# Cross attention outputs in four 32-column tiles, and query spreads in a ring of four slots made by two engines

## What was changed

The values are weighed by pairs of heads: eight products a unit, each of 32 columns of V and ones, in four column tiles of TensorE. The whole result (128 x 256) is copied, turned in two transposes, and divided from the turned tile, where each head's own columns are picked; the mask and the gather are gone. The spreads of the cross attentions lie in four slots. VectorE makes those of even units, GpSimd those of odd ones, each up to four units ahead.

```diff
     def make(self, eng, u):
         shape = [P, 2, HV, S]
-        after(eng, self.used, self.used_base + u - 1)
-        eng.tensor_tensor(self.ring[:, u % 2], f32(self.source[:, :, u * S:u * S + S])...
+        after(eng, self.used, self.used_base + u + 1 - len(self.slots))
+        eng.tensor_tensor(self.slot(u), f32(self.source[:, :, u * S:u * S + S])...
...
+        self.slots = [ring[:, i] for ring in (core.shared.Qh, core.shared.Ql) for i in range(2)]
...
-            after(pe, self.own_ready, u0 + u)
-            for g in range(G):
-                n = H // G * S
-                op = pe.matmul(c.bank67[64 * (g % 2):64 * (g % 2) + 64, 0, n * (g // 2):n * (g // 2) + n],
-                               self.kv.V[:, u, g, :], b["Pr"][:, u % 2, n * g:n * g + n], start=True, stop=True)
+            after(pe, self.e_ready, u0 + u)
+            for p in range(PAIRS):
+                at, r = 2 * PW * (p % TILES), p // TILES
+                op = pe.matmul(c.bank67[at:at + 2 * PW, 0, P * r:P * r + P], self.kv.V[:, u, p, :],
+                               b["Pr"][:, u % 2, P * p:P * p + P], start=True, stop=True)
             op.then_inc(self.pv_done, 1)
...
-            pe.transpose(c.bank67[:, 1, 0:P], b["turned"][:, u % 2, :], con["ident"][:, :]).then_inc(self.e_turned, 1)
+            for r in range(2):
+                op = pe.transpose(c.bank67[:, 1, P * r:P * r + P], b["turned"][:, u % 2, r, :], con["ident"][:, :])
+            op.then_inc(self.e_turned, 1)
...
+    def spread_ahead(self, eng, u):
+
+        eng.wait_ge(self.lo_ready, 2 * self.n + u // (B // 2) + 1)
+        after(eng, self.q16_ready, self.u0 + u + 1 - len(self.slots))
+        self.spread.make(eng, u)
+
     def gpsimd(self, pool, after_unit, between=lambda: None):
...
         for u in range(B):
             if u == 0:
                 self.spread.wait(pool, 0)
-                spread(1)
+                self.spread_ahead(pool, 1)
+                self.spread_ahead(pool, 3)
                 between()
-            if u + 2 < B:
-                spread(u + 2)
+            if u % 2 == 1 and u + 4 < B:
+                self.spread_ahead(pool, u + 4)
...
-        def own_columns(u):
+        def keep_outputs(u):
 
             dve.wait_ge(self.pv_done, u0 + u + 1)
...
-        def gather_columns(u):
...
+            dve.tensor_copy(b["turned"][:, u % 2], c.bank67[:, 0, 0:2 * P].rearrange("p (r n) -> p r n", r=2))\
+               .then_inc(self.e_ready, 1)
...
         maxima(0)
+        self.spread_ahead(dve, 2)
         between()
         for u in range(B):
             turned_maxima(u)
-            if u >= 2:
-                gather_columns(u - 2)
             if u >= 3:
                 outputs(u - 3)
             if u + 1 < B:
...
             if u > 0:
-                own_columns(u - 1)
-        gather_columns(B - 2)
+                keep_outputs(u - 1)
+            if u % 2 == 0 and u + 4 < B:
+                self.spread_ahead(dve, u + 4)
         outputs(B - 3)
-        own_columns(B - 1)
-        gather_columns(B - 1)
+        keep_outputs(B - 1)
         outputs(B - 2)
         outputs(B - 1)
```

More of the change, by code:

```diff
@@ L35 @@
 PER = CK // SK
-G = 4
 PAIRS = H // 2
 HV = H // 2
-GW = D // G
+PW = 2 * DH
+TILES = P // (2 * PW)
 VW = 2 * DH + 1
@@ L91, in mask_constants @@
     heads = [rows % 64 // DH == h for h in range(HV)]
-    groups = [rows % GW // DH == j for j in range(H // G)]
     batches = [rows // 64 == b for b in range(2)]
-    masks = np.stack(heads + groups + batches + [batches[b] for b in range(2) for _ in range(H)], axis=1)
+    masks = np.stack(heads + batches + [batches[b] for b in range(2) for _ in range(H)], axis=1)
     centre = np.tile(np.eye(S) - 1.0 / S, (2, 1))
@@ L100 @@
 N_SELECT = SELECT_MAX + L0_E
-N_MASKS = HV + H // G + 2 + 2 * H + S
+N_MASKS = HV + 2 + 2 * H + S
 def after(eng, sem, count):
@@ L297, in vector_values @@
         dve.wait_ge(self.v_done, self.base + k + 1)
-        dve.tensor_tensor(self.V[:, k * PER:k * PER + PER, :, 0:GW],
-                          self.core.bank45[:, k, :].rearrange("p (b g d) -> p b g d", b=PER, d=GW),
-                          cols(self.bv_all.rearrange("p (g d) -> p g d", d=GW), 1, PER),
+        dve.tensor_tensor(self.V[:, k * PER:k * PER + PER, :, 0:PW],
+                          self.core.bank45[:, k, :].rearrange("p (b g d) -> p b g d", b=PER, d=PW),
+                          cols(self.bv_all.rearrange("p (g d) -> p g d", d=PW), 1, PER),
                           ALU.add).then_inc(self.v_stored, 1)
@@ L339, with __init__, slot @@
 class Spread:
-    def __init__(self, core, done, base, used_base, source, ring, head_mask):
-        self.source, self.ring, self.head_mask = source, ring, head_mask
-        self.done, self.base, self.used, self.used_base = core.sem(done), base, core.sem("spread_used"), used_base
+    def __init__(self, core, done, base, used_base, source, slots, head_mask):
+        self.source, self.slots, self.head_mask = source, slots, head_mask
+        self.done, self.base = (core.sem(done + "_even"), core.sem(done + "_odd")), base // 2
+        self.used, self.used_base = core.sem("spread_used"), used_base
+    def slot(self, u):
+        return self.slots[u % len(self.slots)]
     def make(self, eng, u):
         shape = [P, 2, HV, S]
-        after(eng, self.used, self.used_base + u - 1)
-        eng.tensor_tensor(self.ring[:, u % 2], f32(self.source[:, :, u * S:u * S + S]).unsqueeze(2).broadcast_to(shape),
-                          self.head_mask.unsqueeze(1).unsqueeze(3).broadcast_to(shape), ALU.mult).then_inc(self.done, 1)
+        after(eng, self.used, self.used_base + u + 1 - len(self.slots))
+        eng.tensor_tensor(self.slot(u), f32(self.source[:, :, u * S:u * S + S]).unsqueeze(2).broadcast_to(shape),
+                          self.head_mask.unsqueeze(1).unsqueeze(3).broadcast_to(shape), ALU.mult)\
+            .then_inc(self.done[u % 2], 1)
     def wait(self, eng, u):
-        eng.wait_ge(self.done, self.base + u + 1)
+        eng.wait_ge(self.done[u % 2], self.base + u // 2 + 1)
     def moving(self, u, v):
-        return self.ring[:, u % 2, v].rearrange("p h q -> p (h q)")
+        return self.slot(u)[:, v].rearrange("p h q -> p (h q)")
 class CrossAttention:
@@ L374, in __init__ @@
             core.att = dict(Pr=core.shared.Pr, mneg=core.sb("mneg", [P, 2, P]), mt=core.sb("mt", [P, 2, 2 * S], BF16),
-                            rec=core.sb("rec", [P, 2, 2, H // G]), own=core.sb("att_own", [P, 2, H // G, S]),
-                            turned=core.sb("att_turned", [P, 2, 2 * S]), Q16=core.sb("Q16", [P, 2, 2, HV * S], BF16))
+                            rec=core.sb("rec", [P, 2, PAIRS]), turned=core.sb("att_turned", [P, 2, 2, P]), Q16=core.sb("Q16", [P, 2, 2, HV * S], BF16))
         self.buf = core.att
-        self.spread = Spread(core, "spread_hi", self.u0, self.u0, Q, core.shared.Qh, con["head_mask"])
+        self.slots = [ring[:, i] for ring in (core.shared.Qh, core.shared.Ql) for i in range(2)]
+        self.spread = Spread(core, "spread_hi", self.u0, self.u0, Q, self.slots, con["head_mask"])
         self.projected, self.hi_ready, self.lo_ready = core.sem("q_projected"), core.sem("q_hi"), core.sem("q_lo")
         (self.q16_ready, self.mp_done, self.mneg_ready, self.mt_done, self.mt_ready, self.addm_done, self.exp_done,
-         self.pv_done, self.own_ready, self.e_ready, self.e_turned, self.den_step, self.o_done) = (
+         self.pv_done, self.e_ready, self.e_turned, self.den_step, self.o_done) = (
             core.sem("att_" + s) for s in ("q16_ready", "mp_done", "mneg_ready", "mt_done", "mt_ready", "addm_done",
-                                           "exp_done", "pv_done", "own_ready", "e_ready", "e_turned", "den_step",
+                                           "exp_done", "pv_done", "e_ready", "e_turned", "den_step",
                                            "o_done"))
@@ L511, in copy_queries @@
                 op = act.activation(b["Q16"][rows, u % 2, v, :],
-                                    f32(self.spread.ring[rows, u % 2, v]).rearrange("p h q -> p (h q)"), ACT.Copy)
+                                    f32(self.spread.slot(u)[rows, v]).rearrange("p h q -> p (h q)"), ACT.Copy)
             op.then_inc(self.q16_ready, 1)
@@ L560, in turned_maxima @@
             dve.tensor_copy(b["mt"][:, u % 2, :], c.bank01[:, 0, 0:P]).then_inc(self.mt_ready, 1)
-        def own_columns(u):
+        def keep_outputs(u):
             dve.wait_ge(self.pv_done, u0 + u + 1)
[L565 to L569, removed]
-        def gather_columns(u):
-            dve.wait_ge(self.own_ready, u0 + u + 1)
             after(dve, self.e_turned, u0 + u - 1)
-            dve.tensor_reduce(b["turned"][:, u % 2, :].rearrange("p (g q) -> p g q", g=2),
-                              b["own"][:, :, :, :].rearrange("p g h q -> p g q h"), AX.X, ALU.add).then_inc(self.e_ready, 1)
```

(29 more changed lines are left out.)

## The computation

```python
x = x + L0_xattn(layernorm(x), ctx)       # 16 heads of 8 columns
x = x + L0_attn(layernorm(x)); x = x + L0_ffn(layernorm(x))
x = x + L1_xattn(layernorm(x), ctx, mask)
x = x + L1_attn(layernorm(x)); x = x + L1_ffn(layernorm(x))

def xattn(q, k, v):                       # after the projections and the split in heads
    scores = einsum('bhqd,bhkd->bhqk', q, k) / sqrt(8)
    attn = softmax(scores)
    return einsum('bhqk,bhkd->bhqd', attn, v)   # then @ Wo.T + bo
```

## Baseline

| what | value |
|---|---|
| median of three runs | 280.38 us |
| the profiled execution's own time, and its span | 276.92 us, 275.1 us |
| busy share of the span: PE, DVE, ACT, POOL | 86%, 74%, 51%, 39% |
| window 18 to 46 us (first attention): busy PE, DVE, ACT, POOL | 22.49, 22.14, 19.08, 16.98 of 28 us |
| window 155 to 180 us (second): busy PE, DVE, ACT, POOL | 21.91, 22.54, 18.40, 17.71 of 25 us |
| granted clock in these windows | 0.94, 1.00 |
| starts of GpSimd's spreads in the second attention | 163.40, 167.12, 170.78 us |
| DVE in the second window, mean of one: maxima, mask, gather | 1.23, 0.69, 1.06 us |

### One profiled run, no edit

How to read it: one execution, slowest core, us unless ns; L and a number is a source line. 1 busy time by engine, 2 the same in 40 slices (tenths; PEclk the granted TensorE clock), 3 DMA queues, 4 the chain that set the end, 5 groups by cost and what they waited for, 6 DMA issues and landing times.

```text
span 275.1 us, 3965 instructions; the slowest of 8 cores (270.9 to 275.1 us)
## 1 busy us (share of the span) xinstructions
PE 235.3 (86%) x1357; PEld 150.0 (55%) x1357; DVE 203.3 (74%) x473; ACT 139.3 (51%) x238; POOL 107.9 (39%) x89
## 2 busy tenths in 40 slices
PE   6776998868878986899889888988978979999993
PEld 2444655435435444678444556644547836888861
DVE  7455799974785586897554699978797658888882
ACT  2385587522825523779345477733441216555541
POOL 3128276496072266071042579354960310000000
PEclk9599799999999999999997999999997999999998
DMA  5860000330003000000000003141000000000001
GB/s 135 267 219 0 2 1 4 93 116 0 2 1 116 2 0 0 0 0 2 0 1 1 0 18 102 59 132 41 0 0 2 0 0 2 0 1 0 4 0 38
DMA packets 5156, 9.37 MB, mean 34 GB/s; under 512 B 1168, under 2 KB 2576, under 8 KB 5136
## 3 DMA queue, kind: packets, MB, share of 16 engines
q1 hardware_dynamic: 5136, 9.11, 11.4%
HBM read 8.85 MB, written 0.26 MB: 33 GB/s over the span
## 4 chain that ended last, share of the span: by engine, by line
PE 41%; DVE 23%; POOL 13%; ACT 10%; issue 8%; DMA 3%; SPq 1%; POOLq 0%; DVEq 0%; ACTq 0%
PE bank L1019 6%; PE bank L1023 6%; POOL work_b L351 5%; PE bank L133 3%; POOL moe_l L1530 3%; PE bank L1037 3%; PE bank L469 3%; DMA columns<-in_columns 3%; ACT work_a L524 2%; PE bank L1039 2%; PE bank L1038 2%; DVE work_b L1129 2%; POOL work_c L351 2%; DVE stats L192 2%; DVE att_turned L575 2%
## 5 line engine op out<-in xcount | busy, mean ns | idle before, releaser
L133 PE MATMUL bank<-busy 128*128 128x512 bf16 x199 | 51.9, 398 | 3.1 <-DVE x L677 2.1
L351 POOL TENSOR_TENSOR work_b<-Q,masks 128x1024 fp32r<-128x1024 f32 x14 | 26.6, 1903 | 19.9 <-PE bank L449 13.8
L1530 POOL TENSOR_TENSOR moe_l<-raw,moe_h 128x768 fp32r<-128x768 f32 (+1 forms) x15 | 26.7, 1783 | 19.0 <-ACT moe_h L1525 19.0
L133 PEld LDWEIGHTS bank<-busy 128*128 128x128 bf16 x199 | 19.3, 105 | 24.0 <-issue 6.3
L208 POOL TENSOR_TENSOR rstd<-ve,power 128x2 f32<-128x2 f32 x16 | 11.2, 711 | 47.3 <-DVE ve L186 47.2
L511 ACT ACTIVATE Q<-work_b 64x512 bf16<-64x512 f32 x32 | 20.1, 628 | 18.7 <-POOL work_b L351 17.1
L1088 ACT ACTIVATE work_a<-bank 128x512 f32<-128x512 f32 (+1 forms) x29 | 17.2, 597 | 19.4 <-PE bank L1019 19.3
L553 DVE TENSOR_REDUCE mneg<-bank 128x8 f32<-128x1024 f32 x16 | 19.6, 1224 | 8.8 <-PE bank L434 8.5
L1129 DVE TENSOR_TENSOR work_b<-ffn_h,work_b 128x512 fp32r<-128x512 f32 (+2 forms) x32 | 23.5, 734 | 2.3 <-ACT work_b L1082 2.1
L1082 ACT ACTIVATE work_b<-ffn_h 128x512 fp32r<-128x512 f32 (+2 forms) x32 | 20.1, 629 | 5.2 <-DVE ffn_h L1154 4.5
L1140 DVE TENSOR_TENSOR work_a<-work_a,bank 128x512 f32<-128x512 f32 x24 | 16.5, 686 | 7.3 <-PE bank L1023 7.1
(11 more groups left out here) (199 smaller groups left out, 542.0 us busy)
## 6 DMA issues: line engine op xcount, KB each, us to landing
raw<-in_moe_g SPq DMA_DIRECT2D x4, 384.0 KB, 3.4
raw<-in_moe_u SPq DMA_DIRECT2D x4, 384.0 KB, 3.2
raw<-in_moe_d SPq DMA_DIRECT2D x4, 384.0 KB, 3.1
xattn_W<-in_xattn_W SPq DMA_DIRECT2D x2, 320.0 KB, 8.2
rows<-in_rows SPq DMA_DIRECT2D x1, 640.0 KB, 7.5
la_w<-in_la_w SPq DMA_DIRECT2D x1, 533.0 KB, 7.5
ctxT<-in_ctxT SPq DMA_DIRECT2D x1, 512.0 KB, 5.7
raw<-in_moe_g SPq DMA_DIRECT2D x1, 320.0 KB, 10.5
```

What stands on the lines that cost most here:

```text
L133: pe.matmul(bank, self.busy[:, :], cols(self.busy[:, :], 1, 4), start=True, stop=True)
L351: eng.tensor_tensor(self.ring[:, u % 2], f32(self.source[:, :, u * S:u * S + S]).unsqueeze(2).broadcast_to(shape), self.head_mask.unsqueez ...
L1530: pool.tensor_tensor(lo, w, f32(hi), ALU.subtract).then_inc(lo_done, 1)
```

## Expected

Bounds: VectorE in the first cross attention, the two-slot ring in the second. Gains of 4.2 and 3.2 us, less about 3 for four stalls, plus 1.5 from a shorter start: about 6 off 280.4, so 274.5 us, range 270 to 279.5.

## Timing with the edit

New time over old: 0.9741, so faster.

Twenty runs of each kernel: 276.19 us after (268.53 to 277.52) and 280.57 us before (274.45 to 282.73). The ratio is 0.9741, with a 95% interval of 0.9695 to 0.9786: 2.6% faster.

What follows compares the result with a forecast made beforehand.

Steps and rivals of the forecast that it cites:

- The second attention was bound by the ring of two slots, the first by VectorE: Cross attentions: spreads waiting for slots pace the second, 3.7 us apart; VectorE's copies of the maxima the first, 3.94 us.
- The gain of each unit, 0.5 us in the first attention and 0.4 in the second: Cross attentions: about 0.5 us in each of six units of the first, 0.4 in each of five of the second.
- Twice the weighing instructions and a second transpose: Weighing and transposes of each unit: more instructions over the same columns, one transpose more, a loss of 0.1 us a unit.
- the last weighings before the change, 3.0 us apart: End of the second attention: once the last spread is made, weighings come 3.0 us apart (175.18 and 178.18).
- VectorE's spreads stall the copy of the maxima: four stalls, about 3 us, with 1.5 us given back by a shorter start: Both attentions: two spreads inside each loop stall 0.5 to 1.2 us each, about 3 us; shorter start gives back 1.5.
- The tails gain 1.2 us each: End of each cross attention: a gain of 1.2 us at the tail.
- The way to the other side: collisions of the spreads, and 0.5 us a unit lost on TensorE: Attentions: VectorE's spreads collide with GpSimd's, taking 2.9 us; weighing costs TensorE 0.5 us more; 284 us; slower 0.09.
- the gain ahead of the stalls: Both attentions before subtracting stalls: 4.2 us in the first, 3.2 in the second, 1.5 from the shorter start.

## Review

### Why the prediction was right in direction and in sum, and where its steps missed

The forecast was 274.5 us, about 6 us or 2.1% less; measured was 2.6% less. **The main cause is VectorE's time a unit.** The mask and the gather took 0.70 and 1.05 us, the copy in their place takes 0.41. The new outputs alone, with two slots and GpSimd's spreads as before, brought the two attentions from 75.8 to 70.6 us; when a reduction of 1.34 us a unit was added to them, which gave VectorE its old load and left TensorE's new weighing as it was, the attentions went back to 74.3, on cores at a granted clock of 1.00. The reduction stood wholly ahead of the copy of the maxima, so a part of this can be its place in VectorE's order; the other 1.5 of the 5.2 us were not run apart. The ring of four, with the spreads shared by both engines, brought them from 70.6 to the 68.15 us of the change: 2.45 us more.

- *The second attention was bound by the ring of two slots, the first by VectorE.* Half right. The first was. In the second the rows of the kernel before show three limits side by side, near 3.7 us a unit (timeline: start us, us, engine, line, operation):

```profile
163.40 1.91 POOL L351 TENSOR_TENSOR work_b<-Q,masks 128x1024 fp32r<-128x1024 f32 x1
...
165.26 1.84 POOL L1530 TENSOR_TENSOR moe_l<-raw,moe_h 128x768 fp32r<-128x768 f32 x1
...
167.12 1.90 POOL L351 TENSOR_TENSOR work_b<-Q,masks 128x1024 fp32r<-128x1024 f32 x1
...
168.98 1.84 POOL L1530 TENSOR_TENSOR moe_l<-raw,moe_h 128x768 fp32r<-128x768 f32 x1
...
169.47 1.16 PE L449 MATMUL bank<-work_b,K 128*128 128x512 f32 x4
...
169.87 0.28 DVE L560 CAST mt<-bank 128x128 bf16<-128x128 f32 x1
...
170.78 1.91 POOL L351 TENSOR_TENSOR work_b<-Q,masks 128x1024 fp32r<-128x1024 f32 x1
...
173.63 0.28 DVE L560 CAST mt<-bank 128x128 bf16<-128x128 f32 x1
```

  The spreads were 3.7 us apart, but GpSimd was not idle between them: a spread and a weight split fill the time. The scores that free the slot for the spread at 170.78 ended at 170.63, so the slot came free at almost the same moment. And VectorE's copies of the maxima stood 3.76 us apart already, with 0.1 us of idle time in a unit. With the new outputs alone the second attention stayed at GpSimd's spread and split, 3.65 us a unit, with the slot free 0.4 us earlier. With the ring of four alone, all spreads but the first made by GpSimd, it stayed at 3.74 to 3.78 us, on VectorE. Neither half could lower the pace of the second attention below 3.6 us by itself: outputs alone gained 5.2 us in both attentions, the ring by GpSimd alone 3.5, both together 13.25.
- *The gain of each unit, 0.5 us in the first attention and 0.4 in the second.* Too small: undisturbed intervals fell from 3.95 and 3.7 us to 3.05, by 0.9 and 0.65. One term was of the wrong sign. Twice the weighing instructions and a second transpose were counted as 0.1 us lost on TensorE. In the chains the weighing fell from 1.01 us (with the ring of four and the old outputs) to 0.57, and the transposes of the outputs rose from 0.26 to 0.37. TensorE's whole unit, from start to start, fell from 3.24 us (the unit from 2 to 3 with the old outputs and the ring of four, in which TensorE does not wait) to 3.04. The forecast had also read the last weighings before the change, 3.0 us apart, as the pace without the wait for spreads; those last units have no rough scores behind them (0.46 us in the chain).
- *VectorE's spreads stall the copy of the maxima: four stalls, about 3 us, with 1.5 us given back by a shorter start.* This is the step that missed most. With the whole change, but GpSimd making those spreads, the attentions took 62.55 us in place of 68.15: VectorE's spreads cost 5.6 us. The spreads that stall are three in each attention, not two: the intervals in which one falls are longer by 0.81, 1.26 and 0.66 us in the first and 0.67, 1.26 and 0.86 in the second than with GpSimd's spreads, 5.5 us together. The one for unit 2 stands before the loop, where the forecast had entered a gain. On cores at a granted clock of 1.00, unit 2 begins 10.55 and 10.25 us after the first rough score with the change, and began after 10.27 and 9.25 before: the start became 1.3 us longer in sum. With GpSimd's spreads it was 8.49 and 8.33 us, 2.7 us shorter.
- *The tails gain 1.2 us each.* Right in kind, somewhat small: from the start of the last unit to the last division the first attention took 9.5 us before and 7.7 after, the second 9.0 and 7.6.
- *The way to the other side: collisions of the spreads, and 0.5 us a unit lost on TensorE.* TensorE gained. Collisions are there and small: VectorE's spreads took at most 1.58 us in the attentions, in place of 1.22.

The sum came out near the truth by luck, because two misses partly cancel: the gain ahead of the stalls was 13.25 us and not 8.9, the stalls 5.6 us and not 3. Behind the second attention the median was 1.7 us less, between the attentions 0.15 more, in one execution of each; behind the second the cores of both kernels show the same values, 86.8, 87.8 and 89.3 us, so that the 1.7 us are not shown to come from the change.

### What to carry to other kernels

Where two engines stand near 3.7 us a unit, relief for one shows little until the other is relieved too: expect halves of a change to be worth less than the whole, and find the second limit by adding up each engine's work for a unit. Before work is handed from a waiting engine to one in the critical engine's loop, count its duration against the idle time of that engine *at that place in its order*: VectorE had some 0.5 us a unit left after the change, a spread takes 1.2, and each cost 0.7 to 1.3 us of an attention, while GpSimd had time for all of them once there were four slots.

### What the runs showed of the hardware

The weighing of 128 context rows went from 8 instructions of 256 columns, with 64 columns of weights, in 1.01 to 1.08 us to 16 instructions of 128 columns, with 32 columns of weights, in 0.57 us: the same 2,048 columns in total, 1.8 to 1.9 times as fast. The Trainium skill, "TensorEngine Tiling (Array Packing)", section "Overview", puts the speedup at up to 2 times where a dimension is at most 64 and up to 4 times where it is at most 32; the step between the two is what the trace shows, a little below 2.

Two products with two inputs in SBUF, on VectorE and on GpSimd at once, delay the later one: GpSimd's spread, begun 0.44 us into VectorE's, took 2.54 us in place of 1.90, while VectorE's kept 1.22; begun 0.50 us before the end of one by GpSimd, VectorE's took 1.58 us and GpSimd's kept 1.90. A third, begun 0.36 us before the end of one of GpSimd's weight splits, took 1.45 us. The Trainium skill, "SBUF — State Buffer", section "SBUF: two separate sides", describes an exclusive lock, in which whoever starts first keeps the shared ports for the instruction; the trace agrees in who loses, and the loss, 0.64 us of an overlap of 0.78, 0.36 of 0.50 and 0.23 of 0.36, is each time some 0.14 us less than the whole overlap.
